# Loading and normalising a core's own rows as two tiles in an attention and ternary feed-forward kernel

## The chip, the cores and the metric

The kernel runs as one program on the 8 cores of one Trainium2 chip. Every core computes 256 of the 2048 rows of the output and nothing is exchanged between cores. The metric is the device time in microseconds of the slowest core. Engines are called as in the profile: PE is TensorE (PEld its weight loads), DVE is VectorE, ACT is ScalarE, POOL is GpSimd, SP is SyncE, which here issues all the DMA transfers.

## The reference

The reference is a pre-norm transformer block on x of shape 2 x 1024 x 256, in fp32:

```
x = x + attention(layernorm(x), W_Q, W_K, W_V, W_O)        # 16 heads of 128, causal
x = x + ternary_ffn(layernorm(x))                          # layernorm with gamma and beta, 256 -> 256, bias

attention: q, k, v = x W^T per head; scores = q k^T / sqrt(128); causal mask
           pattern = softmax(scores); out = sum over heads of (pattern v) W_O^T
ternary_ffn: scale = mean |w|; w_q = clip(round(w / (scale + 1e-5)), -1, 1); xn w_q^T + bias
```

## The kernel before

**Tiling.** Each core owns 256 rows of one sequence: 32 rows of every block of 128 ("granules", eight of them, 0 to 7). It needs all 1024 rows of its sequence as keys. The 16 heads run in four groups G of four heads. One granule with four heads gives a tile of 4 x 32 = 128 query rows, so a group has eight score tiles `("s", g, G)`, of 128 to 1024 columns, as the mask is causal.

**Algebra.** Keys are never projected: `qk` is q times W_K, so scores are `qk` times the normalised rows themselves. In the same way `u` is the softmax times the normalised rows, `z` is `u` times W_V, and `o` adds z times W_O to the residual `acc`.

**Precision.** Every fp32 operand is split in a high and a low part of type fp32r, and each product is three matmuls: high x high, low x high, high x low. ACT writes the high part (a copy), DVE or POOL subtracts it from the original to make the low part. So a projection waits first for a high part, then, half way, for a low part.

**Order.** Each engine works through a list of its own, written out at the top of the file: `TENSOR`, `SCALAR`, `VECTOR`, `GPSIMD`, `SYNC` (lines 39 to 123). Engines meet only at semaphores. An item that is not ready holds up everything behind it in its engine's list. The PSUM ring has four banks, so a job of PE waits until the job four places before it was taken by DVE (line 845).

**The head of the kernel**, up to the first score tile, has these items for the first group:

- `("warm", n)` (line 886): n small bf16 matmuls of 128 x 128 whose result nobody reads.
- `("x", p)`: p = 0 to 3 are pairs of 128 key rows, p = 4 (named `OWN`) is the pair of tiles with the core's own 256 rows. In `SYNC` it is a transfer of 256 KB, in `VECTOR` `("stat", p)` are the statistics of two tiles (lines 1033 and 1037), in `SCALAR` `("std", p)` is a logarithm and an exponential (lines 931 and 937), then the rows are scaled, `("rows", p)`, on DVE (line 1049) or, after a shift `("rstd", p)` made by DVE (line 1043), on POOL (line 586). In `TENSOR` `("x", p)` turns the rows by four transposes (line 664) into one ring bank, in `SCALAR` and `VECTOR` the bank is split into high and low (lines 979 and 1065).
- `("q", pair, 0)`: q of two heads, 12 matmuls; needs the own rows turned and W_Q. The W_Q and W_K of the first group come as two halves each, `("load", "q", 0, pair)`, with a high part on ACT (`("high", ...)`, line 925) and a low part on POOL (`("low", ...)`, line 567).
- `("qk", k, 0)`: four jobs of 6 matmuls; needs q of its pair, high and low, and W_K.
- `("mask",)` on DVE (line 994) makes the causal mask from `positions`, which SP loads with `("pos",)`. The first `("max", g, 0)` needs it.
- `("xnh", p)` and `("xn", p)` on POOL split the unturned rows for `u`.

After the head come the score tiles, each with a maximum on DVE (line 1004), an exponential on ACT (line 911) and a transpose on DVE (line 1017) whose result goes by DMA (`wave`) to the layout that `u` needs; ACT (`hip`, line 919) and POOL (`lop`, line 560) split it.

The order in which the head's items stand before, on PE and on SP:

```
TENSOR: warm 70, x 4, warm 7, x 1, q 1, q 0, qk 3, qk 2, x 0, qk 0, qk 1, x 2, warm 6, x 3, then scores 1, 5, 7, 6
SYNC:   x 4, x 1, q half 1, q half 0, k half 1, x 0, x 2, k half 0, x 3, positions, v, o, q of group 1, ...
```

## Time and profile before

| | |
|---|---|
| median of 3 runs | 176.37 us (176.0 to 177.13) |
| profiled execution | 176.0 us |
| its span, slowest core (core 5) | 174.1 us (all cores: 173.2 to 174.1) |
| granted TensorE clock, mean per core | 0.996 to 1.000 |
| busy: PE, PEld, DVE, ACT, POOL | 167.0, 153.8, 103.5, 98.8, 115.1 us |
| DMA moved | 22.97 MB, mean 132 GB/s |

The time of an execution is that of the slowest core: its span from the first to the last instruction, and 1.9 us around it. A share of busy time is an average over stages; the stages are the head (loading, normalising, the first projections), the long middle with four groups of scores, and the end with the feed-forward part and the stores.

### The profile page before, as it was taken

The page shows a single profiled execution, that of the slowest core. Times are in us where ns is not written, and L with a number is a line of the kernel's source. Part 1 is how long each engine was busy: PE and PEld are TensorE (multiplying, and loading weights), DVE is VectorE, ACT ScalarE, POOL GpSimd, SP SyncE. Part 2 cuts the span into 40 slices and gives each one's busy share as a digit, 9 for nine tenths or more (in the row PEclk, how much of TensorE's full clock was granted, in tenths as well). Part 3 has the DMA queues.
Part 4 walks back from the last instruction along what each step waited for, and adds up shares of the span by engine and source line. Part 5 has one row for each costly group of instructions (what it writes and reads, how often), then busy time and mean ns, then how long its engine had stood idle before and what let it go on. Part 6 is the DMA issues. An engine that isn't in the chain of part 4 may idle for free.

```text
span 174.1 us, 3101 instructions; the slowest of 8 cores (173.2 to 174.1 us)
## 1 busy us (share of the span) xinstructions
PE 167.0 (96%) x1110; PEld 153.8 (88%) x1110; DVE 103.5 (59%) x219; ACT 98.8 (57%) x182; POOL 115.1 (66%) x80
## 2 busy tenths in 40 slices
PE   5997999999999999999999999999999999999982
PEld 5996879999998988999988889999988999889971
DVE  2579976896667474876567543746711465312584
ACT  3388776698884147669645244787433459411231
POOL 5269999999998005557995023999996458960230
PEclk9999999999999999999999999999999999999999
DMA  6997306279926970798402643996343334300001
GB/s 136 286 277 233 112 2 188 80 239 209 228 46 190 305 187 4 169 211 210 128 9 64 171 106 83 211 211 216 113 108 76 72 77 137 120 0 0 0 4 60
DMA packets 13071, 22.97 MB, mean 132 GB/s; under 512 B 5632, under 2 KB 6656, under 8 KB 13056
## 3 DMA queue, kind: packets, MB, share of 16 engines
q1 hardware_dynamic: 13056, 22.77, 48.9%
q8 instruction: 9, 0.15, 0.4%
q14 instruction: 6, 0.05, 0.1%
HBM read 12.26 MB, written 0.28 MB: 72 GB/s over the span
## 4 chain that ended last, share of the span: by engine, by line
PE 88%; DVE 8%; ACT 1%; issue 1%; POOL 0%; DVEq 0%; POOLq 0%
PE ring L670 53%; PE scores L670 28%; PE scores L886 4%; PE ring L745 2%; DVE qk L1065 1%; DVE stats L1033 1%; DVE xT L1065 1%; DVE qT L1067 1%; DVE mask L994 1%; DVE own_norm L1105 1%; DVE acc L1098 1%; PE ring L875 1%; DVE shift L1043 1%; DVE mv L1037 0%; ACT ownT L979 0%
## 5 line engine op out<-in xcount | busy, mean ns | idle before, releaser
L560 POOL TENSOR_TENSOR pT<-pT 128x1024 fp32r<-128x1024 f32 (+1 forms) x20 | 46.6, 2352 | 29.8 <-ACT pT L919 29.8
L670 PE MATMUL scores<-xT,qk 128*128 128x512 f32 (+3 forms) x288 | 55.2, 344 | 0.2 <-ACT turn L911 0.2
L670 PE MATMUL ring<-pT,xn 128*128 128x512 f32 (+3 forms) x288 | 54.3, 344 | 0.0
L670 PEld LDWEIGHTS ring<-pT,xn 128*128 128x128 f32 x288 | 47.7, 188 | 6.4
L670 PEld LDWEIGHTS scores<-xT,qk 128*128 128x128 f32 x288 | 46.2, 189 | 5.3 <-issue 0.3
L1004 DVE CUSTOM_DVE_ANT_0 scores<-scores,mask 128x256 f32<-128x256 f32 (+7 forms) x32 | 24.4, 764 | 15.8 <-PE scores L670 15.1
L911 ACT ACTIVATE turn<-scores,negmax 128x256 f32<-128x256 f32 (+7 forms) x30 | 21.5, 719 | 19.6 <-DVE negmax L1004 19.3
L1065 DVE TENSOR_TENSOR uT<-ring,uT 128x512 fp32r<-128x512 f32 x16 | 11.0, 688 | 25.9 <-ACT uT L979 25.9
L1017 DVE STREAM_TRANSPOSE turn<-turn 128x768 f32<-128x768 f32 (+7 forms) x26 | 20.0, 780 | 7.4 <-ACT turn L911 7.2
L979 ACT ACTIVATE uT<-ring 128x512 fp32r<-128x512 f32 x16 | 9.5, 595 | 24.2 <-PE ring L670 24.1
L919 ACT ACTIVATE pT<-pT 128x1024 fp32r<-128x1024 f32 (+1 forms) x20 | 20.4, 1032 | 0.5 <-DMA pT<-turn 0.5
L670 PE MATMUL ring<-qT,wk_s 128*128 128x256 f32 x96 | 13.8, 288 | 1.1 <-DVE qT L1067 1.1
L670 PEld LDWEIGHTS ring<-qT,wk_s 128*128 128x128 f32 x96 | 12.3, 190 | 1.6 <-DVE qT L1067 1.3
L567 POOL TENSOR_TENSOR wq_s<-wq_raw,wq_s 128x1024 fp32r<-128x1024 f32 (+1 forms) x5 | 9.8, 1961 | 5.5 <-ACT wq_s L925 5.3
L670 PE MATMUL ring<-ownT,wq_s 128*128 128x256 f32 x96 | 12.6, 284 | 0.0
L670 PE MATMUL ring<-uT,wv_s 128*128 128x256 f32 x96 | 12.6, 284 | 0.0
L979 ACT ACTIVATE qk<-ring 128x512 fp32r<-128x512 f32 x16 | 9.5, 600 | 5.3 <-PE ring L670 4.8
L670 PEld LDWEIGHTS ring<-ownT,wq_s 128*128 128x128 f32 x96 | 12.0, 191 | 0.1
L670 PEld LDWEIGHTS ring<-uT,wv_s 128*128 128x128 f32 x96 | 12.0, 192 | 0.0
L567 POOL TENSOR_TENSOR wk_s<-wk_raw,wk_s 128x1024 fp32r<-128x1024 f32 (+1 forms) x5 | 9.8, 1965 | 2.9 <-ACT wk_s L925 2.8
L1065 DVE TENSOR_TENSOR qk<-ring,qk 128x512 fp32r<-128x512 f32 x16 | 10.6, 684 | 1.6 <-ACT qk L979 1.3
L886 PE MATMUL scores<-ident_b 128*128 128x128 bf16 x83 | 7.5, 273 | 1.9 <-POOL ident_b L543 1.9
(111 smaller groups left out, 195.3 us busy)
## 6 DMA issues: line engine op xcount, KB each, us to landing
pT<-turn SPq DMA_DIRECT2D x48, 128.0 KB, 2.3
pT<-turn SPq DMA_DIRECT2D x48, 64.0 KB, 2.4
wv_raw<-in_stream SPq DMA_DIRECT2D x4, 512.0 KB, 3.9
wo_raw<-in_stream SPq DMA_DIRECT2D x4, 512.0 KB, 6.0
keys_raw<-inv_rows SPq DMA_DIRECT2D x4, 512.0 KB, 6.1
wq_raw<-in_stream SPq DMA_DIRECT2D x3, 512.0 KB, 6.6
wk_raw<-in_stream SPq DMA_DIRECT2D x3, 512.0 KB, 4.5
keys_raw<-in_stream SPq DMA_DIRECT2D x4, 256.0 KB, 5.2
```

What stands on the lines that cost most here:

```text
L560: pool.tensor_tensor(chunk(half, LO, c, G), f32(chunk(half, LO, c, G)), f32(chunk(half, HI, c, G)), ALU.subtract).then_inc(plo_ready, 1)
L567: pool.tensor_tensor(lo, raw, f32(hi), ALU.subtract).then_inc(w_ready[which] if pair is None else w_half[which][pair], 1)
L670: mm = pe.matmul(dst, stationary(a), moving(m), start=(first and i == 0), stop=(last and i == len(kinds) - 1), skip_group_check=True)
L745: mm = pe.transpose(dst[:, at * P:(at + 1) * P], tile, ident[:, :])
L875: mm = pe.matmul(dst[:, at:at + D], affine_r[:, a, x, kd:kd + 1].broadcast_to([P, P]), wf_s[:, kd, :], start=(at == 0 and i == 0), stop=(i ...
L886: pe.matmul(scores[:, 1, BANK:BANK + P], ident_b[:, :], ident_b[:, :], start=True, stop=True)
L911: act.activation(where, columns, ACT.Exp, bias=negmax[:, n % 2:n % 2 + 1], scale=-1.0, accum_out=rowsum[:, G, g:g + 1]).then_inc(probs_rea ...
L919: act.activation(chunk(half, HI, c, G), f32(chunk(half, LO, c, G)), ACT.Copy).then_inc(phi_ready, 1)
L979: ins = act.activation(hi, src, ACT.Copy, scale=1.0 if scale is None else scale)
L1004: dve.tensor_tensor_reduce(out=tile, in0=tile, in1=mask[:, S - granule_end(g):S], scale=-1.0, scalar=FAR, op0=ALU.add, op1=ALU.min, accum_ ...
L1017: dve.transpose(turned_probs(g), turned_probs(g)).then_inc(flip_ready, 1)
L1065: ins = dve.tensor_tensor(lo, src, f32(hi), ALU.subtract)
```

## The change

The pair of own rows, `p = 4`, becomes two items, 7 and 8, of one tile of 128 rows each, with a transfer of 128 KB, statistics, deviation and scaling of their own: tile 0 (item 7) is scaled by DVE, tile 1 (item 8) by ACT. The transposes stay one job `("x", 4)` in one bank, but take tile 0 first and then tile 1, and wait for each by itself. In SBUF the two halves of the first W_Q now lie one after the other (`raw_part`), so that each half is 2 KB in a row per partition; before, it was two pieces of 1 KB.

All five lists are ordered anew. In the head: 40 small matmuls stand in front (70 before), then x 4, 11 small ones, q 0, 14 small ones, x 0, q 1, the four qk, x 1, x 3, x 2, and scores 0, 3, 7, 6. SP loads the own tiles, q half 0, x 0, positions, q half 1, x 3, k half 0, x 1, k half 1, x 2. The mask stands on DVE before the low part of x 4. The low part of q half 1 moves from POOL to DVE, the scaling of rows 1 from DVE to POOL, and the split of W_O of the first group from ACT and POOL to POOL alone. Further back, the sum of the feed-forward weights stands earlier, two low parts of z move from POOL to DVE, and at the end the two tiles change places.

```diff
 TENSOR = (
-    ("warm", 70), ("x", 4), ("warm", 7, 1), ("x", 1), ("q", 1, 0), ("q", 0, 0), ("qk", 3, 0), ("qk", 2, 0), ("x", 0),
-    ("qk", 0, 0), ("qk", 1, 0), ("x", 2), ("warm", 6, 2), ("x", 3), ("s", 1, 0), ("s", 5, 0), ("s", 7, 0),
+    ("warm", 40), ("x", 4), ("warm", 11, 1), ("q", 0, 0), ("warm", 14, 2), ("x", 0), ("q", 1, 0), ("qk", 1, 0),
+    ("qk", 0, 0), ("qk", 2, 0), ("qk", 3, 0), ("x", 1), ("x", 3), ("x", 2), ("s", 0, 0), ("s", 3, 0), ("s", 7, 0),
 ...
 SCALAR = (
-    ("std", 4), ("std", 1), ("high", "q", 0, 1), ("x", 4), ("high", "q", 0, 0), ("x", 1), ("high", "k", 0, 1),
+    ("std", 8), ("std", 7), ("rows", 8), ("high", "q", 0, 0), ("x", 4), ("high", "q", 0, 1), ("std", 0),
+    ("high", "k", 0, 0), ("q", 0, 0), ("std", 3), ("x", 0), ("std", 1), ("high", "k", 0, 1), ("q", 1, 0),
 ...
 VECTOR = (
-    ("stat", 4), ("stat", 1), ("rows", 4), ("rows", 1), ("x", 4), ("x", 1), ("stat", 0), ("stat", 2), ("rstd", 0),
-    ("q", 1, 0), ("q", 0, 0), ("rstd", 2), ("stat", 3), ("qk", 3, 0), ("qk", 2, 0), ("rstd", 3), ("x", 0),
-    ("qk", 0, 0), ("qk", 1, 0), ("x", 2), ("mask",), ("max", 1, 0), ("x", 3), ("max", 5, 0), ("flip", 5, 0),
+    ("stat", 8), ("stat", 7), ("rstd", 8), ("rows", 7), ("stat", 0), ("mask",), ("x", 4), ("low", "q", 0, 1),
+    ("rstd", 0), ("stat", 3), ("stat", 1), ("rstd", 3), ("q", 0, 0), ("x", 0), ("stat", 2), ("rstd", 1), ("q", 1, 0),
+    ("qk", 1, 0), ("rstd", 2), ("qk", 0, 0), ("qk", 2, 0), ("qk", 3, 0), ("x", 1), ("max", 0, 0), ("x", 3), ("x", 2),
 ...
 GPSIMD = (
-    ("clear", 1), ("low", "q", 0, 1), ("low", "q", 0, 0), ("low", "k", 0, 1), ("xnh", 1), ("rows", 0),
+    ("clear", 1), ("low", "q", 0, 0), ("rows", 0), ("low", "k", 0, 0), ("rows", 3), ("low", "k", 0, 1), ("rows", 1),
+    ("rows", 2), ("xnh", 1), ("xnh", 2), ("xnh", 3), ("xn", 3), ("low", "q", 1), ("low", "k", 1), ("xnh", 0),
+    ("xn", 1), ("xn", 2), ("xn", 0), ("split", "v", 0), ("low", "q", 2), ("split", "o", 0), ("low", "k", 2),
 ...
 SYNC = (
-    ("x", 4), ("x", 1), ("load", "q", 0, 1), ("load", "q", 0, 0), ("load", "k", 0, 1), ("x", 0), ("x", 2),
+    ("x", 8), ("x", 7), ("load", "q", 0, 0), ("x", 0), ("pos",), ("load", "q", 0, 1), ("x", 3), ("load", "k", 0, 0),
+    ("x", 1), ("load", "k", 0, 1), ("x", 2), ("load", "v", 0), ("load", "o", 0), ("load", "q", 1), ("load", "k", 1),
 ...
+OWN_ROWS = (7, 8)
 ...
+        def raw_part(which, pair):
+            if which == "q" and pair is not None:
+                return wq_raw[:, pair, :].rearrange("p (k c) -> p k c", k=KD)
+            return weight_part(RAW[which], which, pair)
 ...
-                    if p == OWN:
-                        sp.dma_start(acc[:, :, :], block_of(item, OT)).then_inc(x_in[p], 16)
+                    if p in OWN_ROWS:
+                        t = OWN_ROWS.index(p)
+                        sp.dma_start(acc[:, t:t + 1, :], block_of(item, 1)).then_inc(x_in[p], 16)
 ...
+            def turn_own_rows(dst):
+                for j, p in enumerate(OWN_ROWS):
+                    wait_rows(pe, p)
+                    for kd in range(KD):
+                        mm = pe.transpose(dst[:, (OT * kd + j) * P:(OT * kd + j + 1) * P],
+                                          own_norm[:, j, kd * P:(kd + 1) * P], ident[:, :])
+                return mm
```

## Rows read from the trace of the kernel before

**Rows 1.** The page: busy us, share of the span and instructions of one engine.

```profile
PE 167.0 (96%) x1110; PEld 153.8 (88%) x1110; DVE 103.5 (59%) x219; ACT 98.8 (57%) x182; POOL 115.1 (66%) x80
```

**Rows 2.** Four stretches of the span: length, busy time by engine, granted clock, DMA.

```profile
0.00:18.86 18.86, 15.74 (x152) 15.12 (x152) 12.53 (x40) 11.83 (x26) 12.43 (x24) 1.00 0.83 234
18.86:22.09 3.23, 3.06 (x22) 2.62 (x20) 2.97 (x7) 2.27 (x5) 3.15 (x4) 1.00 0.10 39
22.09:168.20 146.11, 146.11 (x933) 134.82 (x934) 84.67 (x164) 83.55 (x148) 98.57 (x53) 1.00 0.47 124
168.20:174.10 5.90, 2.11 (x11) 1.25 (x9) 3.34 (x11) 1.10 (x4) 0.96 (x2) 1.00 0.13 44
```

**Rows 3.** Chain of work that ended last: start us, us, what.

```profile
1.87 6.48 PE scores L886 x70
...
19.62 1.06 DVE mask L994
```

**Rows 4.** Timeline of DVE in the head: start us, us, what, idle before.

```profile
3.43 0.75 DVE L1033 BATCH_NORM_STATS2 stats<-acc 128x6 f32<-128x256 f32 x2 [2.40 <-DMA acc<-in_stream]
...
5.37 0.71 DVE L1049 TENSOR_SCALAR own_norm<-acc,mv,rstd 128x256 f32<-128x256 f32 x2
...
9.46 0.69 DVE L1065 TENSOR_TENSOR ownT<-ring,ownT 128x512 fp32r<-128x512 f32 x1 [2.58 <-ACT ownT L979]
...
11.08 0.74 DVE L1033 BATCH_NORM_STATS2 stats<-keys_raw 128x6 f32<-128x256 f32 x2
...
12.02 0.72 DVE L1033 BATCH_NORM_STATS2 stats<-keys_raw 128x6 f32<-128x256 f32 x2
...
13.52 1.27 DVE L1067 SCALAR_TENSOR_TENSOR qT<-ring,qT 128x512 fp32r<-128x512 f32 x2
14.71 0.15 DVE L1043 SCALAR_TENSOR_TENSOR shift<-mv,rstd 128x2 f32<-128x2 f32 x1
```

**Rows 5.** Timeline of PE in the head, core 5.

```profile
8.18 0.61 PE L664 MATMUL ring<-ident,own_norm 128*128 128x128 f32 x4
...
9.48 3.15 PE L670 MATMUL ring<-ownT,wq_s 128*128 128x256 f32 x24
12.46 0.67 PE L670 MATMUL ring<-qT,wk_s 128*128 128x256 f32 x4
14.25 1.22 PE L670 MATMUL ring<-qT,wk_s 128*128 128x256 f32 x8 [1.12 <-DVE qT L1067]
15.31 0.60 PE L664 MATMUL ring<-ident,keys_raw 128*128 128x128 f32 x4
15.66 1.91 PE L670 MATMUL ring<-qT,wk_s 128*128 128x256 f32 x12
17.41 0.60 PE L664 MATMUL ring<-ident,keys_raw 128*128 128x128 f32 x4
```

**Rows 6.** Timeline of ACT in the head, core 5.

```profile
6.02 0.61 ACT L925 ACTIVATE wq_s<-wq_raw 128x512 fp32r<-128x512 f32 x1
```

**Rows 7.** Timeline of POOL in the head, core 5.

```profile
6.71 1.29 POOL L567 TENSOR_TENSOR wq_s<-wq_raw,wq_s 128x512 fp32r<-128x512 f32 x1 [3.33 <-ACT wq_s L925]
...
13.70 1.09 POOL L586 TENSOR_SCALAR keys_raw<-keys_raw,rstd,shift 128x256 f32<-128x256 f32 x2
```

**Rows 8.** Small matmuls by stretch: PE busy (number that touch it), PEld, granted clock, DMA.

```profile
4.00:5.00 1.00, 1.00 (x12) 1.00 (x11) 1.00 0.44 102
...
6.00:7.00 1.00, 1.00 (x12) 1.00 (x11) 1.00 1.08 367
7.00:8.00 1.00, 1.00 (x21) 1.00 (x19) 1.00 1.08 330
```

**Rows 9.** Core 7, the DMA issued third: KB, us from issue to landing.

```profile
wq_raw<-in_stream SPq DMA_DIRECT2D x1, 256.0 KB, 6.0
```

**Rows 10.** Timelines of POOL and PE in the middle, core 5.

```profile
53.25 2.41 POOL L560 TENSOR_TENSOR pT<-pT 128x1024 fp32r<-128x1024 f32 x1
...
54.12 4.79 PE L670 MATMUL ring<-pT,xn 128*128 128x512 f32 x24
```

More of the change, by code:

```diff
@@ L99 @@
+    ("flip", 3, 3), ("u", 1, 1, 2), ("max", 4, 3), ("flip", 4, 3), ("u", 1, 0, 2), ("max", 6, 3), ("max", 7, 3),
[4 rows of a table added]
 )
 GPSIMD = (
-    ("clear", 1), ("low", "q", 0, 1), ("low", "q", 0, 0), ("low", "k", 0, 1), ("xnh", 1), ("rows", 0),
-    ("low", "k", 0, 0), ("rows", 2), ("rows", 3), ("xn", 1), ("xnh", 2), ("xn", 2), ("xnh", 0), ("low", "q", 1),
-    ("low", "k", 1), ("xn", 0), ("split", "v", 0), ("low", "q", 2), ("xnh", 3), ("xn", 3), ("low", "o", 0),
-    ("low", "k", 2), ("clear", 0), ("low", "q", 3), ("lop", 1, 1, 0), ("lop", 1, 2, 0), ("lop", 1, 3, 0),
@@ new lines @@
+    ("lop", 0, 0, 1), ("lop", 0, 1, 1), ("low", "k", 3), ("low", "v", 1), ("lop", 1, 1, 1), ("lop", 1, 3, 1),
+    ("lop", 1, 2, 1), ("lop", 1, 0, 1), ("tern",), ("lop", 0, 0, 2), ("lop", 0, 1, 2), ("low", "o", 1),
+    ("lop", 1, 1, 2), ("lop", 1, 0, 2), ("zlo", 0, 1), ("lop", 1, 3, 2), ("lop", 1, 2, 2), ("zlo", 1, 1),
+    ("low", "v", 2), ("lop", 0, 1, 3), ("lop", 0, 0, 3), ("low", "o", 2), ("lop", 1, 0, 3), ("lop", 1, 1, 3),
+    ("low", "v", 3), ("low", "o", 3), ("zlo", 0, 3), ("bias", 0), ("bias", 1),
@@ L130, in blocks @@
         if item[0] in ("x", "load"):
-            row = 2 * D if item[0] == "x" or len(item) == 4 else HEADS * D
+            row = D if item[0] == "x" and item[1] in OWN_ROWS else 2 * D if item[0] == "x" or len(item) == 4 else HEADS * D
             at[item] = n, row
@@ L208, in needs_shift @@
     def needs_shift(p):
-        return ("rows", p) not in VECTOR or p > OWN
+        return ("rows", p) not in VECTOR or OWN < p <= OWN + OT
     ln_no, steps = {}, 0
@@ L290, in attention_ffn @@
         one, zero, eps, unused = consts[:, 0:1], consts[:, 1:2], consts[:, 2:4], consts[:, 4:5]
-        x_in = [sem(f"x{p}_in") for p in range(OWN + 1)]
+        x_in = {p: sem(f"x{p}_in") for p in (*range(OWN), *OWN_ROWS)}
         pos_in, small_in, wf_in = sem("pos_in"), sem("small_in"), sem("wf_in")
@@ L563, in low_weights @@
             def low_weights(which, G, pair=None):
-                raw, hi, lo = (weight_part(ap, which, pair) for ap in (RAW[which], parts_of(which, G)[:, HI], parts_of(which, G)[:, LO]))
+                raw = raw_part(which, pair)
+                hi, lo = (weight_part(parts_of(which, G)[:, part], which, pair) for part in (HI, LO))
                 pool.wait_ge(w_hi, weight_no[(which, G) if pair is None else (which, G, pair)])
@@ L658, in turn_rows @@
                     pe.wait_ge(probs_ready, len(tile_no))
-                rows = [own_norm[:, t % OT, :] if p == OWN else rows_of(t) for t in ln_tiles(p)]
+                rows = [rows_of(t) for t in ln_tiles(p)]
                 n = len(rows)
@@ L1019, in low_weights @@
             def low_weights(which, G, pair=None):
-                raw, hi, lo = (weight_part(ap, which, pair) for ap in (RAW[which], parts_of(which, G)[:, HI], parts_of(which, G)[:, LO]))
+                raw = raw_part(which, pair)
+                hi, lo = (weight_part(parts_of(which, G)[:, part], which, pair) for part in (HI, LO))
                 dve.wait_ge(w_hi, weight_no[(which, G) if pair is None else (which, G, pair)])
@@ L1194 @@
             if item[0] == "x":
-                rows = own if 2 * item[1] * P == S else x[b, 2 * item[1] * P:2 * (item[1] + 1) * P]
-                mine[n:n + P * row] = rows.reshape(2, P, D).transpose(1, 0, 2).reshape(-1)
+                p = item[1]
+                rows = own.reshape(2, P, D)[OWN_ROWS.index(p)] if p in OWN_ROWS else x[b, 2 * p * P:2 * (p + 1) * P]
+                mine[n:n + P * row] = rows.reshape(-1, P, D).transpose(1, 0, 2).reshape(-1)
         in_maps.append({**shared, "stream": mine, "positions": positions})
```

96 lines of the change are left out of this document (49 added, 47 removed), and 38 rows, old and new, of tables (SCALAR, TENSOR, VECTOR).

## The prediction

> **What bounds the kernel now.** I read the page first: PE is busy for 167.0 of 174.1 us [rows 1]. A share is an average, so next the busy time by stretch [rows 2]: from 22.09 to 168.20 us PE is busy for all of 146.11 us. There only less matmul work could shorten the kernel, and the change takes no product away. The last 5.90 us, a chain through both own tiles, keep their structure with the tiles exchanged. What is left is the head, up to the first score tile at 18.86 us. PE looks busy there too (15.74 us), but 83 small matmuls that nobody reads are part of it. The real work, by its starts [rows 5], is 5 jobs of four transposes at about 0.45 (8.18 to 8.63 is one, the next small matmuls begin there), 2 q jobs at 1.49 (9.48 to 12.46) and 4 qk jobs at 0.88 (15.66 to 17.41): 2.2 + 3.0 + 3.5 = 8.7 us. So some 10 us of the 18.86 are not real work. As the same real work stands ahead of the first score tile before and after, **the time of that tile is the whole question**: a microsecond there is one of the span, as long as the middle stays dense.
>
> The chain of waits says what holds the head [rows 3]: 6.48 us of the 70 small matmuls, then pieces of DVE up to the mask. The DVE timeline shows why [rows 4]: the own rows are scaled at 5.37 + 0.71 = 6.08, PE turns them only at 8.18, when the small matmuls are through [rows 5], and DVE stands idle for 2.58 us until 9.46. From then on it is the bound; PE waits 1.12 us for the low part of q [rows 5].
>
> **The change, part by part.** All is worked out on core 5, the slowest.
>
> *Small matmuls.* Of 70, 40 stay in front. In a microsecond at the slow pace 12 touch the window [rows 8], about 9.3 of them start in it; forty take about 4.3 us, from 1.87 to 6.2. The 25 others stand where PE would wait anyway: 11 while ACT splits the own rows, 14 before x 0. They cost nothing as long as those waits last (else 25 at the fast pace of about 0.058, from x21 in a microsecond of which some 17 start in it, 1.4 us).
>
> *Own rows as two tiles.* Now the rows are ready 2.65 us after DVE sees the transfer (3.43 to 6.08) [rows 4]. With two tiles in turn, half of the statistics (half of the pitch 12.02 - 11.08 = 0.94) and half of the scaling (0.35) leave the path, as ACT scales the one tile and DVE the other: 0.8 less, 5.3. Against it stand an additional logarithm and exponential on ACT and a second transfer whose landing I don't see apart; bound 6.1, no gain. Either way it is there when the forty end at 6.2, so its own worth is nothing and the small matmuls decide. Then four transposes (0.61 fast, up to 1.0 slow) and the high part (0.61, by the like copy [rows 6]) give 7.4 to 7.9 for q 0, which now starts at 9.48 [rows 5].
>
> *The new chain.* The next late thing is x 0, since it stands ahead of q 1 on PE's list and needs six steps of DVE first. I count from the moment S when x 0 has landed and DVE is free (5.3 to 6.1): statistics 0.94, mask 1.06 [rows 3], low part of the own rows 0.64 (1.27 for two such [rows 4]), low part of q half 1 0.64 (moved here from POOL, where it takes 1.29 [rows 7]), shift 0.15: 3.4. POOL scales rows 0: 1.09 [rows 7], with hops 1.15. Then PE without a break: x 0 0.45, q 1 1.49, four qk 3.5, x 1, x 3 and x 2 1.35: 6.8. The first score tile starts at S + 11.4. Beside it DVE has, from S to the low part of the last qk, four statistics 3.8, mask 1.06, nine low parts 5.6 and four shifts 0.6: 11.0, less than the 11.4 and hidden; it becomes late if S is not its only gap. ACT and POOL stand behind these two: POOL's moved scaling of rows 1 (1.09) sits where it waited 3.33 us, and is done by S + 9.5.
>
> *S* is unknown. x 0 is now the last part of the first 768 KB; before, that was the transfer issued third, which took 6.0 us on core 7 [rows 9], so landed at 7.6 (issued at 1.6), while on core 5 it had landed by 6.02 [rows 6]. It was one of the halves in 1 KB pieces, behind a dip of the rate (102 GB/s from 4 to 5 us, 367 later [rows 8]). Whether 2 KB pieces take the dip away no row shows. Ends: 7.6 (nothing gained) and 5.3 (landed before DVE is free). There is a floor besides: the low part of the own rows needs their high part, at 7.9 on a core whose pace rises as late as here (x12 up to 7.0, x21 after [rows 8]), and 0.94 + 1.06 lie ahead of it, so S counts as 5.9 at least on such a core. I take 6.1, nearest to core 5, with the piece size worth a little.
>
> **Sum.** 6.1 + 11.4 = 17.5 against 18.86: 1.35 us less. Against it I set 0.15 for hops, bank waits and the first scores: 1.2. The profiled execution, 176.0 (174.1 and 1.9 around it), becomes 174.8; it stands 0.37 under the median of 176.37, so on that scale **175.2**.
>
> *The middle.* Ahead of its first `lop`, POOL gets the high part of W_O's split (at most 2.41, as a subtraction of the same 1024 columns [rows 10]) and rows 1 (1.09), and loses one low part of 1.29: 2.2 more at most. Its last `lop` of group 0 ends at 53.25 + 2.41 = 55.66, and the low product that needs it starts two thirds into the 4.79 from 54.12, at 57.3 [rows 10]: 1.6 us of cover. At the worst 0.6 us of waiting; I take nothing, as a copy should be shorter than the subtraction, and keep 0.6 for the range.
>
> **Rivals.** *One, the transfers really get faster* (0.22): whole pieces fill the dip, x 0 is there at 5.3 on every core and the pace of PE has risen by 6. First score tile at 5.3 + 11.4 = 16.7, 2.1 us less: 174.3. For it speaks the dip, which comes when the first 1 KB pieces are due; against it that cores with a late rise keep the floor of 5.9.
>
> *Two, the chain stays as long as it was* (0.18): on one core x 0 lands as late as the third transfer of core 7, S = 7.6, first scores at 19.0, 0.15 later than now: 176.5. For it speaks that the place in the order is the same; against it that core 7 itself did not lose by it before, as the small matmuls lay over the wait.
>
> *Three, slower: PE stays slow* (0.10). The granted clock reads 1.00 throughout, yet the small matmuls go from x12 to x21 per microsecond at about 7.0 [rows 8], a factor of two by their starts, as between 1.2 and 2.4 GHz, and till then PE was never idle. After the forty, PE has gaps: before q 0, before its low products, before x 0. If on one core the rise comes only after q 1, x 4, q 0, x 0 and q 1 (4 us) take twice as long; about 1 us of it lies in the waits, 3 remain, less the 1.2 gained: 178.2. It decides from the point where the pace has not risen when q 0 starts, at 7.9. The Trainium skill's page "TensorE: Matmul & The Clock Gate", section "Part 1: The HAM clock gate", says that the half rate is the default and that sustained activity releases it; it speaks against fewer small matmuls in front, and by it the time would be this rival's wherever the gaps count as idleness. By the rows above the trace agrees on the two rates; that gaps hold it down no row shows: the wait of 1.12 us at 13 us is followed by q and qk jobs at the same pace [rows 5].
>
> **How the numbers follow.** My forecast (gain 0.5 to 1.7) has 0.50. A measurement of this kernel can tell about 1% from no change, 1.76 us. Faster by more needs under 174.6: rival one and the edge of the forecast, 0.24. Slower by more needs over 178.1: rival three, 0.11 with what I don't see. Within 1%: 0.65. The range reaches from 173.9 (rival one and a little) to 176.9 (rival two with part of the 0.6 in the middle); rival three is left out.
>
> **What would show it.** Right: first score tile at 17.2 to 18 us on the slowest core, q 0 at 7.4 to 7.9, DVE gap before the low part of the own rows gone, PE without idle time from there to 168. Wrong in S: x 0's statistics on DVE start after 7. Wrong in the count: PE waits for x 0 or q 1 beyond S + 4.6. Rival three: first q matmuls at the pace of the slow rows. The middle: PE waits for POOL between 40 and 60 us. If the first score tile comes early and the time does not, the prediction's basis, a dense middle, is wrong.

## The result and the profile after

The changed kernel takes 1.0088 times the time of the one before (95% interval 1.0063 to 1.0113): about 177.7 us against 176.2, where 175.2 was forecast, with 176.9 as the upper end. The ratio counts only executions in which no cores were held at a lower clock throughout, five of the changed kernel here. The profiled one took 178.78 us. PE is busy 0.9 us longer than in [rows 1]; the page (busy us, share of the span and instructions by engine):

```profile
PE 167.9 (95%) x1092; PEld 154.3 (87%) x1092; DVE 107.0 (60%) x221; ACT 99.1 (56%) x184; POOL 114.9 (65%) x80
```

Spans and mean granted clock by core show that the cores are no longer alike (before: 173.2 to 174.1):

```profile
core 0: 177.0 us, clock 0.977
core 1: 174.4 us, clock 1.000
core 2: 173.9 us, clock 1.000
core 3: 176.3 us, clock 0.990
core 4: 175.9 us, clock 0.990
core 5: 174.7 us, clock 0.996
core 6: 174.4 us, clock 0.995
core 7: 173.9 us, clock 0.996
```

Before and after, the span of a core comes apart into four terms: the start of the first score tile, 151.3 us in which PE is busy (151.2 to 151.5 on the 16 cores), the idle time of PE between the first scores and its last matmul, and 2.9 to 3.1 us behind that matmul. So two numbers decide a core: the start of the first score tile, and **the rest** behind it (the span less that start), 155.0 to 155.4 us before.

| | forecast | after, core 2 | after, core 0 |
|---|---|---|---|
| x 4 turned | 6.2 | 6.12 | 5.62 |
| q 0 starts | 7.4 to 7.9 | 7.86 | 6.96 |
| S, x 0 has landed | 6.1 | 6.72 | 6.75 |
| x 0 turned | S + 4.55 | 11.33 (S + 4.61) | 13.00 (S + 6.25) |
| first scores | S + 11.4 = 17.5 | 18.06 (S + 11.34) | 21.61 (S + 14.86) |
| rest behind them | 155.2 | 155.84 | 155.38 |

**Core 0.** The chain of work that ended last (start us, us, what) begins with a transfer, where it began with the small matmuls [rows 3]:

```profile
3.05 7.25 DMA wq_raw<-in_stream
10.32 0.64 ACT wq_s L947
10.98 0.69 DVE wq_s L1046
11.85 1.10 POOL keys_raw L598 x2
13.00 1.11 PE ring L686 x4
14.11 3.85 PE ring L692 x18
```

The transfer is q half 1. Its high part on ACT, its low part on DVE and then the scaling of rows 0 on POOL stand one behind the other, and PE turns x 0 last. The timelines of DVE and ACT in the same stretch show that both engines stood idle for it, DVE first for the positions (start us, us, what; the bracket is the idle time before, and what ended it). DVE no longer waits for the own rows' high part as in [rows 4]; its gap has moved behind them:

```profile
8.29 0.29 DVE L1016 TENSOR_SCALAR mask<-positions 128x128 bf16<-128x128 f32 x1 [0.48 <-DMA positions<-in_positions]
8.49 0.69 DVE L1088 TENSOR_TENSOR ownT<-ring,ownT 128x512 fp32r<-128x512 f32 x1
10.98 0.69 DVE L1046 TENSOR_TENSOR wq_s<-wq_raw,wq_s 128x512 fp32r<-128x512 f32 x1 [1.80 <-ACT wq_s L947]
```

```profile
10.32 0.63 ACT L947 ACTIVATE wq_s<-wq_raw 128x512 fp32r<-128x512 f32 x1 [3.42 <-DMA wq_raw<-in_stream]
```

PE's timeline has the two gaps that follow, before the low products of q 0 and before x 0:

```profile
6.96 1.62 PE L692 MATMUL ring<-ownT,wq_s 128*128 128x256 f32 x8
9.23 0.74 PE L692 MATMUL ring<-ownT,wq_s 128*128 128x256 f32 x4 [0.66 <-DVE ownT L1088]
9.81 0.95 PE L908 MATMUL scores<-ident_b 128*128 128x128 bf16 x14
13.00 1.11 PE L686 MATMUL ring<-ident,keys_raw 128*128 128x128 f32 x4 [2.23 <-POOL keys_raw L598]
```

Then the clock comes back down. In three stretches of this core (length, busy time of PE, PEld, DVE, ACT and POOL, granted clock, DMA) the granted clock falls to 0.50, that is 1.2 GHz; the record has it at 0.5 from 11.89 on, for 6.8 us:

```profile
10.00:12.00 2.00, 0.77 (x14) 0.59 (x11) 1.02 (x3) 1.45 (x4) 0.15 (x1) 0.97 1.05 318
12.00:14.00 2.00, 1.00 (x5) 1.00 (x6) 1.93 (x9) 1.31 (x4) 2.00 (x3) 0.50 1.02 303
...
18.00:20.00 2.00, 2.00 (x16) 2.00 (x16) 1.06 (x4) 1.85 (x5) 0.90 (x2) 0.82 0.90 258
```

Against the forecast core 0 is 4.1 us late at the first scores: 0.65 in S, 1.70 from S to x 0, and 1.76 at the low pace behind it (8.61 instead of 6.85). Cores 3 and 4 show the same with 3.4 us at 0.5.

The other executions left no trace, but the mean clock of each core is on record. In the profiled executions of this case a core whose clock fell in the head has a mean of 0.977 to 0.990, every other core 0.993 or more. By that mark at least one core fell in each of the five counted executions of the changed kernel, and the slowest core was each time one that fell. Of the 71 counted executions of before that were timed beside the kernels below, 5 have such a core.

**Core 2** had no such fall. Its first scores come 0.46 earlier than before (18.52), and still it ends no earlier (173.9 against 173.6). Two timelines, PE's and then POOL's, show where that went:

```profile
36.53 0.64 PE L692 MATMUL ring<-ownT,wq_s 128*128 128x256 f32 x4
38.14 1.22 PE L692 MATMUL ring<-ownT,wq_s 128*128 128x256 f32 x8 [0.97 <-POOL wq_s L579]
```

```profile
35.67 2.41 POOL L579 TENSOR_TENSOR wq_s<-wq_raw,wq_s 128x1024 fp32r<-128x1024 f32 x1
```

PE waits for the low part of W_Q's group 2 in the product `("q", 0, 2)`, 0.50 to 0.98 us on every core. Before, on the same core, the product began at 38.40, when POOL had had that low part since 32.96 + 2.41 = 35.37:

```profile
38.40 3.04 PE L670 MATMUL ring<-ownT,wq_s 128*128 128x256 f32 x24
```

```profile
32.96 2.41 POOL L567 TENSOR_TENSOR wq_s<-wq_raw,wq_s 128x1024 fp32r<-128x1024 f32 x1
```

### The profile page after: what moved, and what is told of

Its sections match the earlier page's. It is cut to its first block, busy times and chain, and to the rows that moved or that the text cites. A ratio compares the mean times of both kernels' runs of the same rounds, so it can differ in the third digit from the quotient of the medians.

```text
span 177.0 us, 3070 instructions; the slowest of 8 cores (173.9 to 177.0 us)
## 1 busy us (share of the span) xinstructions
PE 167.9 (95%) x1092; PEld 154.3 (87%) x1092; DVE 107.0 (60%) x221; ACT 99.1 (56%) x184; POOL 114.9 (65%) x80
## 4 chain that ended last, share of the span: by engine, by line
PE 76%; POOL 13%; DMA 4%; DVE 3%; SPq 1%; issue 1%; ACT 1%; DVEq 0%
PE ring L692 52%; PE scores L692 22%; DMA wq_raw<-in_stream 4%; POOL xn L592 3%; POOL wq_s L579 3%; POOL xn L588 2%; POOL wv_s L566 1%; POOL wk_s L579 1%; PE ring L767 1%; POOL keys_raw L598 1%; POOL wv_s L563 1%; PE ring L686 1%; DVE own_norm L1128 1%; DVE acc L1121 1%; PE ring L897 1%
## 5 line engine op out<-in xcount | busy, mean ns | idle before, releaser
L571 POOL TENSOR_TENSOR pT<-pT 128x1024 fp32r<-128x1024 f32 (+1 forms) x20 | 47.2, 2376 | 18.1 <-ACT pT L941 18.0
L1026 DVE CUSTOM_DVE_ANT_0 scores<-scores,mask 128x128 f32<-128x128 f32 (+7 forms) x32 | 24.3, 766 | 17.9 <-PE scores L692 17.7
L933 ACT ACTIVATE turn<-scores,negmax 128x128 f32<-128x128 f32 (+7 forms) x30 | 21.6, 719 | 21.4 <-DVE negmax L1026 21.3
L692 PE MATMUL ring<-ownT,wq_s 128*128 128x256 f32 x96 | 15.1, 306 | 1.4 <-DVE ownT L1088 0.7
L692 PEld LDWEIGHTS ring<-ownT,wq_s 128*128 128x128 f32 x96 | 13.4, 207 | 2.2 <-POOL wq_s L579 1.0
L692 PEld LDWEIGHTS ring<-qT,wk_s 128*128 128x128 f32 x96 | 13.0, 207 | 0.0
L579 POOL TENSOR_TENSOR wv_s<-wv_raw,wv_s 128x1024 fp32r<-128x1024 f32 x3 | 7.2, 2400 | 6.9 <-ACT wv_s L947 6.9
L579 POOL TENSOR_TENSOR wq_s<-wq_raw,wq_s 128x1024 fp32r<-128x1024 f32 (+1 forms) x4 | 8.5, 2132 | 3.1 <-ACT wq_s L947 3.1
```

The costliest lines, as they stand in the source:

```text
L571: pool.tensor_tensor(chunk(half, LO, c, G), f32(chunk(half, LO, c, G)), f32(chunk(half, HI, c, G)), ALU.subtract).then_inc(plo_ready, 1)
L579: pool.tensor_tensor(lo, raw, f32(hi), ALU.subtract).then_inc(w_ready[which] if pair is None else w_half[which][pair], 1)
L692: mm = pe.matmul(dst, stationary(a), moving(m), start=(first and i == 0), stop=(last and i == len(kinds) - 1), skip_group_check=True)
L933: act.activation(where, columns, ACT.Exp, bias=negmax[:, n % 2:n % 2 + 1], scale=-1.0, accum_out=rowsum[:, G, g:g + 1]).then_inc(probs_rea ...
L1026: dve.tensor_tensor_reduce(out=tile, in0=tile, in1=mask[:, S - granule_end(g):S], scale=-1.0, scalar=FAR, op0=ALU.add, op1=ALU.min, accum_ ...
```

## Experiments

The theories: **A**, gaps of PE bring the clock down, and that sets the time. **B**, the head of every core waits for q half 1's transfer, and the clock is a by-product. **C**, POOL's late low part costs every core in the middle. D to G came up on the way and stand in the expectations. All results in one table; "first scores" is the mean of the 8 cores (lowest to highest), "rest" the mean of what lies behind, "fell" the cores whose clock went back to 0.5 in the head; these three columns are those of the profiled execution.

| kernel | ratio to before (95% interval) | first scores | rest | fell |
|---|---|---|---|---|
| before | 1 | 18.59 (18.19 to 18.89) | 155.14 | none |
| after | 1.0088 (1.0063 to 1.0113) | 19.28 (18.06 to 21.61) | 155.79 | 0, 3, 4 |
| e1_fill | 1.0118 (1.0076 to 1.0160) | 19.13 (18.76 to 19.52) | 156.21 | none |
| e2_front70 | 1.0098 (1.0066 to 1.0129) | 19.18 (18.63 to 20.20) | 156.02 | none |
| e3_order | 1.0065 (1.0043 to 1.0087) | 18.87 (18.39 to 19.51) | 156.01 | none |
| e4_mid | 1.0089 (1.0057 to 1.0120) | 19.07 (18.48 to 21.16) | 155.56 | 5, 6 |
| a0_again | 1.0106 (1.0077 to 1.0135) | 19.19 (18.48 to 20.93) | 155.99 | 5 |
| e7_pos | 1.0088 (1.0032 to 1.0144) | 18.35 (17.16 to 19.10) | 155.95 | none |
| e5_both | 1.0055 (1.0033 to 1.0077) | 18.95 (18.05 to 19.85) | 155.37 | none |
| e8_all | 1.0055 (1.0033 to 1.0076) | 18.65 (17.76 to 19.57) | 155.99 | none |
| b1_front40 | 0.9989 (0.9964 to 1.0013) | 18.06 (17.65 to 18.71) | 155.13 | none |
| b2_halves | 0.9999 (0.9983 to 1.0016) | 18.59 (17.87 to 19.26) | 155.07 | none |
| b3_parts | 1.0085 (1.0056 to 1.0114) | 19.08 (18.42 to 20.49) | 155.07 | none |
| e6_one_pair | 1.0072 (1.0044 to 1.0099) | 18.52 (18.09 to 19.42) | 156.04 | none |
| d1_two_loads | 1.0012 (1.0000 to 1.0024) | 19.04 (18.85 to 19.26) | 155.19 | none |
| e9_fit | 1.0013 (0.9998 to 1.0029) | 17.87 (17.37 to 18.59) | 156.11 | none |
| c1_x0_third | 1.0057 (1.0042 to 1.0072) | 18.49 (18.18 to 18.90) | 155.43 | none |

By the clock of the cores a core fell in 5 of 5 counted executions of after, 2 of 2 of a0_again, 5 of 6 of e4, 8 of 10 of b3, 4 of 7 of e7, 4 of 8 of e6, 1 of 7 of e1, 1 of 10 of b1 and 1 of 4 of c1, and in none of e2, e3, e5, e8, e9, b2 and d1. Where a kernel has both kinds, those with a fall are longer in the mean: 178.53 against 176.98 us in e7, 178.17 against 177.43 in e4, 178.00 against 177.43 in e6, 177.99 against 177.45 in b3. So a fall has a price, and the ratios above contain it.

### e1_fill and e2_front70: more small matmuls

e1_fill:

```diff
-("q", 0, 0), ("warm", 14, 2), ("x", 0)
+("q", 0, 0), ("warm", 38, 2), ("x", 0)
```

> The changed kernel with one edit: 38 small matmuls instead of 14 between q 0 and x 0, so about 1.4 us more of work nobody reads in the place where PE waits (0.5 to 2.5 us by core). Theory A (the gaps before x 0 and in q 0 make the TensorE clock fall to half on some cores, 0, 3 and 4 in the profile, and that sets the time): no core shows a granted clock of 0.5 between 8 and 20 us, the slowest first score tile comes at 19 to 20 us instead of 21.6, slowest span about 175.5, time 0.5 to 1% below the changed kernel's 177.7, about that of before. Theory B (only the late transfer of q half 1 holds the head, the clock is a by-product without weight): the clock may stay up, but the first score tile stays at 21 to 22 us on the cores with late transfers and the time at 177.7 or above, as the cores with short gaps lose up to 0.9 us.

e2_front70:

```diff
-("warm", 40), ("x", 4)
+("warm", 70), ("x", 4)
```

> The changed kernel with 70 small matmuls in front instead of 40, as before the change; all else as changed. Theory A: x 4 comes 1.5 to 2 us later, so the gap before x 0 shrinks from up to 2.5 to under 1 us; the clock does not fall, slowest first score tile at 19 to 20 us, time about 176.5 to 177. If instead the number in front only sets when the clock rises (my rival three as I wrote it): the same as theory A. Theory B: x 0 is held by the transfer anyway, first score tile and time stay as in the changed kernel, 177.7.

In neither did the clock fall in the profiled execution, and neither was faster. Both bring a cost of their own: in e1 the fill costs the cores whose gap was short, in e2 x 4 is turned at 7.2 to 8.4 instead of 5.6 to 6.8. So to keep the clock up does not win the time back, as B said; what the fall costs by itself these two do not tell. In e2 one core kept a gap as long as those ahead of a fall. PE's timeline of core 7, and its stretch of 13 to 15 us at clock 1.00:

```profile
13.33 0.66 PE L686 MATMUL ring<-ident,keys_raw 128*128 128x128 f32 x4 [2.33 <-POOL keys_raw L598]
```

```profile
13.00:15.00 2.00, 1.67 (x14) 1.67 (x15) 1.97 (x7) 1.60 (x6) 1.88 (x3) 1.00 0.98 268
```

### e3_order: x 0's chain ahead of what waits for q half 1

In ACT's list, then in DVE's:

```diff
-("x", 4), ("high", "q", 0, 1), ("std", 0)
+("x", 4), ("std", 0), ("high", "q", 0, 1)
...
-("mask",), ("x", 4), ("low", "q", 0, 1), ("rstd", 0), ("stat", 3)
+("x", 4), ("rstd", 0), ("mask",), ("low", "q", 0, 1), ("stat", 3)
```

> The changed kernel with another order on two engines, no work added or removed: on ACT the deviation of rows 0 stands ahead of the high part of q half 1, on DVE the low part of the own rows and the shift of rows 0 stand ahead of the mask and of the low part of q half 1. So x 0 no longer waits for the transfer of q half 1. Theory A and B both: x 0 is turned at about 10 to 10.5 us instead of 11.2 to 13.0, PE's gap before it is under 0.6 us, the clock does not fall. Then the first score tile stands at 17 to 18 us on every core (18.1 to 21.6 now), slowest span 173.5 to 174.5, time 175.5 to 176.2 with the gap of 0.9 us at q 2 still there. If q 1 then waits for its low part as long as x 0 did, the gain stays under 1 us and the clock falls as before: 177.

x 0 came at 10.5 to 12.2 (11.2 to 13.0 after) and no clock fell in any execution, so B's link holds. With no work added, 1.0065 is what is lost without falls, though its interval overlaps that of after. The first scores gained nothing beyond the falls: 18.87 in the mean, where the cores without a fall had 18.43 in after and 18.95 in a0_again, since PE then runs into the next transfers. Its timeline on core 2 has x 0 without a gap, then waits for two low parts of W_K, the first of them behind k half 0, which landed at 11.20:

```profile
10.64 0.66 PE L686 MATMUL ring<-ident,keys_raw 128*128 128x128 f32 x4
...
13.28 2.40 PE L692 MATMUL ring<-qT,wk_s 128*128 128x256 f32 x12 [0.31 <-POOL wk_s L579]
16.02 1.84 PE L692 MATMUL ring<-qT,wk_s 128*128 128x256 f32 x10 [0.35 <-POOL wk_s L579]
```

### e4_mid: the product q 0 2 two jobs later

In PE's list, and the same order in ACT's and DVE's:

```diff
-("qk", 1, 1), ("q", 0, 2), ("t", 1, 0), ("qk", 2, 1), ("q", 1, 2)
+("qk", 1, 1), ("t", 1, 0), ("qk", 2, 1), ("q", 0, 2), ("q", 1, 2)
```

> The changed kernel with one job moved on PE, ACT and DVE: the first q job of group 2 stands behind the turning of probabilities t 1 and the third qk of group 1 instead of ahead of them, as POOL's low part of W_Q comes about 1 us after PE gets there. Theory C (POOL's late low part costs every core 0.5 to 1.0 us in the middle and takes away what the head gains): PE's idle time at that job goes from 0.8 to 1.0 us to under 0.1, spans fall by 0.5 to 1.0 on all cores, time about 176.8. Against it (the wait only moves to the next job that needs POOL): idle time appears elsewhere between 36 and 60 us and the time stays at 177.7.

C holds: on the four cores that neither fell nor waited elsewhere the rest is 155.2 to 155.4, back at before's, where 155.84 stood after. Two others waited 0.64 and 0.90 us at score tiles from 45 to 53 us. Two cores fell, and the slowest of them (176.2) set the time; the one execution without a fall took 177.43.

### a0_again and e7_pos: the changed kernel once more, and the positions last

a0_again has no edit. e7_pos, in SP's list and then in DVE's:

```diff
-("x", 0), ("pos",), ("load", "q", 0, 1), ("x", 3)
+("x", 0), ("load", "q", 0, 1), ("x", 3)
...
-("x", 2), ("load", "v", 0)
+("x", 2), ("pos",), ("load", "v", 0)
...
-("stat", 0), ("mask",), ("x", 4)
+("stat", 0), ("x", 4)
...
-("x", 1), ("max", 0, 0)
+("x", 1), ("mask",), ("max", 0, 0)
```

> The changed kernel once more, unedited, so that its edits can be compared with it on one chip. Its profiled run before showed first scores between 18.06 and 21.61 by core, three cores with their clock back at 0.5, and x 0 turned at 11.2 to 13.0. Theory A (gaps bring the clock down, and that sets the time): again one to three cores at 0.5 for 3.4 or 6.8 us, and the core that ends last is one of them; ratio 1.005 to 1.012. Theory B (q half 1's transfer holds the head of every core, the clock is a by-product): low q half 1 on VectorE begins at 8.5 to 11.0 and rows 0 on GpSimd right behind it on every core, whether the clock falls there or not; the same ratio. Theory C (the late low part of W_Q's group 2 takes 0.5 to 1.0 us in the middle): the wait ahead of the product q 0 2 is between 0.5 and 1.0 us on every core.

> The transfer of the positions is issued behind x 2's instead of ahead of q half 1's, and VectorE's mask stands just ahead of the first maximum; the rest as in the changed kernel. Theory B: q half 1 lands some 0.9 us earlier (7.6 to 9.4 instead of 8.55 to 10.3), x 0 is turned at 10.4 to 12.1, the first scores come 0.5 to 0.9 us earlier on cores that waited for nothing else, and the slowest span is 174.0 to 176.0 (about 176.5 to 177.2 in all). Theory A: the gap ahead of x 0 shortens by as much, so that fewer cores fall to 0.5; where none falls, the same time. A third theory (D: the head is bound by all the bytes up to the last rows, not by one piece): x 0 comes earlier, but qk 0, qk 1 and qk 2 then wait for K and for x 2, whose landings (12.5 to 13.9) stay, and the first scores stay within 0.3 us of where they were.

Unedited, one core of eight fell, with 176.5, and the others were at 174.3 to 175.5, so without that core the time would have been 1.0 us less and still above before. In e7 q half 1 landed at 8.76 in the mean (9.51 in a0_again), the first scores came 0.84 earlier (0.60 against the seven cores without a fall) and no clock fell in the profiled execution, as B said. The time followed where no core fell: 176.83 to 177.13 in three executions, where I had put 176.5 to 177.2. The four with a fall took 178.35 to 178.85, which makes the interval wide. The rest stayed at 155.95, now with 0.33 us at `s 7 0`, behind the mask that I had moved.

### e5_both and e8_all: the edits together

e5_both is e3 and e4 together; e8_all adds e7.

> The order edit of e3_order (std 0, rstd 0 and mask ahead of what waits for q half 1) and the middle edit of e4_mid (t 1 0 and qk 2 1 ahead of q 0 2) together. e3 alone gave 177.54 with first scores at 18.4 to 19.5 and no fall of the clock, but still 0.92 to 0.97 us at q 0 2; e4 alone took that wait to 0.15 but left two cores that fell to 0.5. If the middle wait costs every core what it shows (C) and the falls come from the gap ahead of x 0 (A), the two gains add: spans 0.8 us below e3's, slowest about 174.6 to 174.9, 176.6 to 177.0 in all, ratio 1.002 to 1.005. If the wait only moves on to the next product in the middle, the time stays at e3's 177.5.

> e5_both with the positions' transfer behind x 2's and the mask just ahead of the first maximum. Theories B and C together: x 0 at 10.0 to 11.5, first scores at 17.5 to 18.8, the wait at q 0 2 below 0.2, slowest span 173.0 to 174.0, 175.2 to 176.4 in all, ratio 0.995 to 1.002. Theory D (the last rows bound the head): first scores at 18.3 to 19.2 as in e3, and no better than e5_both within 0.2 us.

Both 1.0055. The wait at q 0 2 was gone in both and no clock fell in any execution, but the first scores stayed at 18.95 and 18.65: on core 2 of e8 x 0 was turned at 9.67, and then q 1 waited 1.17 us for the same q half 1, which landed at 10.70. There, taking q half 1 off x 0's way only hands the wait to q 1. On the other seven cores PE waits 0.2 to 0.4 us at a time between x 0 and the first scores, mostly for low parts of W_K. D is right in that part.

### b1_front40, b2_halves, b3_parts: the named parts in the old orders

b1 is before with `("warm", 40)` for 70. b2 is before with `raw_part` (contiguous halves). b3 is the changed code, with both parts and the two own tiles, in before's five lists, of which SP's, DVE's and ACT's change:

```diff
-("x", 4), ("x", 1), ("load", "q", 0, 1)
+("x", 8), ("x", 7), ("x", 1), ("load", "q", 0, 1)
...
-("stat", 4), ("stat", 1), ("rows", 4)
+("stat", 8), ("stat", 7), ("rstd", 8), ("rows", 7), ("stat", 1)
...
-("std", 4)
+("std", 8), ("std", 7), ("rows", 8)
```

> The kernel before with 40 small matmuls in front of x 4 where it has 70; its orders, its one transfer of own rows and its W_Q in 1 KB pieces stay. Theory A (fewer small matmuls let gaps in, and the clock comes down): x 4 at 6.1 to 6.8 instead of 7.2 to 8.2, then gaps, one or more cores back at 0.5 for 3.4 us, time above 177.5. Theory E (the loss sits in the new order of transfers and jobs, not in the count): no fall, since the old order has x 1 and q half 1 landed by 7.6 when PE comes to them; q 1 starts at 7.4 to 8.2 and the first scores come 0.7 to 1.5 us earlier than before (17.2 to 18.0), 174.7 to 175.7, ratio 0.991 to 0.997. A third: the chain on VectorE from the low part of x 4 on is bound by later transfers (x 3 lands at 11.4 to 13.1), and first scores and time stay within 0.3 us of before.

> The kernel before with the two halves of the first W_Q one after the other, so that they come in 2 KB pieces; nothing else. Its x 4 waits for the 70 small matmuls anyway. If the piece size speeds the queue up (the first rival of the prediction): x 0, x 2 and x 3 land 0.3 to 1 us earlier than before (10.2, 10.8 and 12.5 in the mean of the cores), the time stays at 176.2 as the landings are covered. If not: landings within 0.3 us of before. Time in both cases within 0.2 per cent of before.

> The three named parts of the change alone (own rows as two tiles, contiguous halves, forty in front), in the old orders of all five lists: x 1 behind the own tiles in the queue, then q half 1, q half 0, k half 1, x 0. Theory E (the new orders lose): as b1_front40, first scores at 17.0 to 18.0, no fall of the clock, no wait at q 0 2, 174.5 to 175.7. Theory A (forty in front alone brings the falls): one to three cores at 0.5 for 3.4 us, over 177.5. If the two tiles are worth something beside b1, x 4 comes earlier than in b1_front40; my prediction says it does not.

Forty in front lose nothing: a fall in one of ten executions (177.51), first scores 0.53 us earlier in the mean, a time that can't be told from before. The piece size does nothing: the third transfer lands at 6.96 in b2, at 6.62 before, the last x at 12.93 and 12.47. **The two own tiles lose about one per cent** (b3 against b1). In eight of b3's ten executions a core fell, but the two others, 177.32 and 177.59, lose as well. What the second transfer does shows in the DMA rate by microsecond (last column, GB/s), here for core 6 of b1 and then of b3 (columns as in the stretches above):

```profile
3.00:4.00 1.00, 1.00 (x13) 1.00 (x11) 0.28 (x1) 0.00 (x0) 0.39 (x2) 1.00 1.78 283
4.00:5.00 1.00, 1.00 (x12) 1.00 (x11) 0.96 (x6) 0.20 (x1) 0.00 (x0) 1.00 0.35 23
```

```profile
3.00:4.00 1.00, 1.00 (x13) 1.00 (x11) 0.58 (x3) 0.00 (x0) 0.39 (x2) 1.00 1.35 57
4.00:5.00 1.00, 1.00 (x12) 1.00 (x11) 0.69 (x4) 0.86 (x4) 0.00 (x0) 1.00 0.79 123
```

Both have a dip, on all 8 cores, b3 one microsecond earlier. In b1 two transfers of 256 KB land ahead of it (3.65 and 4.53 in the mean) and the third at 7.07; in b3 two of 128 KB (3.22 and 3.72), and the third, x 1, at 6.11. x 1 was the second and there at 4.53. PE's timeline of core 6 of b3 then waits for rows 1:

```profile
9.06 0.66 PE L687 MATMUL ring<-ident,keys_raw 128*128 128x128 f32 x4 [1.38 <-DVE keys_raw L1073]
```

### e6_one_pair: the changed orders with one pair

The changed lists with `("x", 4)`, `("stat", 4)`, `("rows", 4)`, `("std", 4)` for the two tiles, in before's code with contiguous halves. In this kernel the low part of q half 1 is subtracted from columns in the old layout; its size and waits are the same, but the numbers of that half are not the reference's.

> The changed kernel's orders, forty and halves, but the own rows as one pair again: one transfer of 256 KB, statistics of the pair, both tiles scaled on VectorE. If the two tiles have a worth of their own, x 4 comes later than the 5.6 to 6.8 of the changed kernel by 0.5 to 1.0 us, and PE waits for it behind the forty. By the prediction (own worth nothing) x 4 comes within 0.3 us. In either case x 0's gap should be as long or shorter, since x 0 waits for q half 1 and not for x 4, so the first scores and the time are within 0.3 per cent of the changed kernel's (177.0 to 178.3).

x 4 came at 5.75 to 6.48: the two tiles gain nothing. q half 0, now second, landed at 4.69 instead of 5.80, yet PE can't use it earlier. The loss stays, 1.0072, with a fall in four of eight executions, from the waits for x 0 (0.50 to 0.98) and at q 0 2 (0.93 to 0.99).

### d1_two_loads: one transfer as two

Against before; DVE waits for both halves:

```diff
-sp.dma_start(acc[:, :, :], block_of(item, OT)).then_inc(x_in[p], 16)
+for half in (slice(0, P // 2), slice(P // 2, P)):
+    sp.dma_start(acc[half, :, :], block_of(item, OT)[half]).then_inc(x_in[p], 16)
```

> The kernel before with the transfer of the own rows issued as two, of 64 partitions each, in pieces of 2 KB as before; statistics, scaling, 70 small matmuls and orders stay. Theory F (what is issued third lands behind the dip, whatever its size): x 1, third now, lands at 5.5 to 6.7 where it landed at 4.4 to 5.2; statistics 1 stand ahead of the own rows' scaling on VectorE, so x 4 and x 1 come later, q 1 starts 0.5 to 1.5 us later on some cores, first scores 18.8 to 20, ratio 1.004 to 1.010. Theory G (the 1 KB pieces or the work by tile are the cause): x 1 lands within 0.3 us of before, and the time is before's within 0.3 per cent.

x 1 landed at 5.95 in the mean (4.71 before), with pieces of 2 KB: it is the number of transfers, F. DVE's timeline of core 3 shows the wait:

```profile
6.73 0.75 DVE L1034 BATCH_NORM_STATS2 stats<-keys_raw 128x6 f32<-128x256 f32 x2 [1.81 <-DMA keys_raw<-in_stream]
```

The first scores came 0.45 us later, but the time grew by 0.12 per cent only, less than I expected, as the 70 small matmuls still stand over most of the delay. With 40 in front (b3) that cover is gone; no run has the two halves alone with 40 in front. The Trainium skill's page "DMA: Bandwidth & Descriptors", section "Rules for kernel authors", advises one transfer over all partitions rather than two for disjoint halves of them; this run agrees, with 1.24 us for what is queued next.

### e9_fit: all the waits found, taken away at once

The lists of e8_all with the own rows as one pair, and q half 1's low part from the new layout.

> The changed orders and forty in front with the own rows as one pair again, std 0 and rstd 0 ahead of what waits for q half 1, the positions behind x 2, the mask ahead of the first maximum, and t 1 0 and qk 2 1 ahead of q 0 2. If the waits found are the whole loss: first scores at 17.3 to 18.3, no fall of the clock, no wait over 0.3 us in the middle, slowest span 173.0 to 174.0, 175.2 to 176.2 in all, ratio 0.994 to 1.000. If the transfers up to k half 1 (landing at 11.8 to 13.3) hold qk 2 whatever the order: first scores at 18.0 to 19.3 as in e8_all, 176.5 to 177.2, ratio 1.002 to 1.006.

1.0013: nearly all of the loss is gone. The first scores come at 17.87, close to the forecast's 17.5 and 0.72 earlier than before. No core fell in any execution. But the rest is 156.11, 0.97 more than before, so nothing is gained. On every core 0.33 us of it is `s 7 0`, behind the late mask, and 0.15 is qk 2 1; on cores 5 and 6, the slowest with 175.0, scores at 45 to 53 us wait for the exponential, as this wait row of core 5 shows (us in total, times, longest):

```profile
PE scores L676 <- ACT turn L917: 1.2, 3, 0.6
```

### c1_x0_third: x 0 third in b1's order

Against b1, in SP's list and in DVE's; besides, ACT has x 4 ahead of the high part of q half 1, and POOL rows 0, 2 and 3 ahead of xnh 1:

```diff
-("x", 4), ("x", 1), ("load", "q", 0, 1), ("load", "q", 0, 0), ("load", "k", 0, 1), ("x", 0)
+("x", 4), ("x", 1), ("x", 0), ("load", "q", 0, 1), ("load", "q", 0, 0), ("load", "k", 0, 1)
...
-("rows", 1), ("x", 4), ("x", 1), ("stat", 0), ("stat", 2), ("rstd", 0), ("q", 1, 0)
+("rows", 1), ("stat", 0), ("x", 4), ("x", 1), ("stat", 2), ("q", 1, 0), ("rstd", 0)
```

> b1_front40 (the kernel before with 40 in front) with x 0 issued third, ahead of the W_Q halves, its statistics in the gap that VectorE has ahead of the low part of x 4, and rows 0, 2 and 3 on GpSimd ahead of the split of x 1. In b1 VectorE has no pause from 10.1 on, where x 0 has landed, up to the first scores at 18.06 in the mean, so 0.9 us of statistics brought forward should come off. If so: first scores at 17.0 to 17.9, slowest span 172.5 to 173.3, 174.6 to 175.5 in all, ratio 0.992 to 0.997. If W_Q's half 1, which now lands some 0.9 us later (8.0), holds q 1 instead: PE waits for it up to 1 us longer, first scores within 0.3 us of b1, ratio 0.997 to 1.002.

Slower than b1, and slower than I had put even the rival. q half 1 landed at 7.75, 0.7 later than in b1, and PE's waits on core 3 are these:

```profile
PE ring L670 <- POOL wk_s L567: 0.8, 1, 0.8
PE ring L670 <- POOL wq_s L567: 0.6, 1, 0.6
...
PE ring L670 <- ACT wq_s L925: 0.5, 1, 0.5
```

Two are for the weights of q 1; the first (in the product begun at 14.83) is for the low part of k half 0. Two more executions of c1, 179.13 and 181.72 us, are not in its ratio; cores fell in them too (mean clocks of 0.976 to 0.984). No version here beats before by more than can be measured; b1_front40 comes nearest.

## Why the prediction was wrong

**What bounds the kernel: right, but for one condition.** The start of the first scores and the idle time behind them account for every span of the two kernels, with 151.3 us of PE's work between. The condition "as long as the middle stays dense" did not hold: the sign I had set for that, first scores that come early while the time does not, was met on core 2.

**Small matmuls: right.** x 4 at 5.6 to 6.8, q 0 at 6.9 to 8.1; b1 shows that forty alone cost nothing.

**Own rows: right in the new order, but the price was looked for in the wrong place.** x 4 gained nothing from two tiles (e6). I bounded the second transfer by its own landing. Its cost falls on what is third in the queue: 1.24 us in d1, and in b3 about a per cent of the time in all, with the falls that came with it.

**S: too early by 0.84 us.** x 0 had landed at 6.56 to 7.58, 6.94 in the mean, not 6.1. Of my two ends, 5.3 and 7.6, I took the value near core 5's landing; over the cores of before the third transfer landed at 5.7 to 7.6, and its mean, 6.62, would have given 18.0.

**The new chain: the step that failed.** The sum has "low part of q half 1 0.64" as work of DVE. That work waits for a transfer, a wait that I put at nothing, as I never set the transfer beside the chain: q half 1 is issued behind x 0 and the positions and landed at 8.55 to 10.30, so that DVE could begin only at 9.3 on core 2 and at 10.98 on core 0. On the five cores without a fall the total from S to the first scores was nevertheless 11.2 to 11.6, as forecast, by two errors that cancel: the mask took 0.25 to 0.38 us where I had 1.06, and the wait for q half 1 filled what it left (0.75 us idle on core 2). (The nine low parts of 0.64 in the sum beside it make 5.8, not 5.6, which changes nothing.) Where the transfer came at 9.35 to 10.30 x 0 was 0.8 to 1.7 us later than forecast, and the mark I had set, "beyond S + 4.6", was passed. These three cores are the ones that fell, and core 0, the slowest, set the time: 1.70 us of this wait and 1.76 at the low pace behind it. e3, e7 and e8 show the link by moving it.

**The middle: the wrong place.** I compared POOL with PE at the first `lop` and took 0. The work that was late was POOL's low part of W_Q's group 2, which on core 2 ends 2.7 us later than before (38.08 against 35.37) for a product that PE reaches 1.9 us earlier (36.53 against 38.40). Ahead of it POOL's new list has rows 1 (1.10), xnh 3 (1.04) and xn 3 (1.29) and lacks the low part of q half 1 (1.29). It cost 0.50 to 0.98 us on every core; e4 took it away and the rest fell to before's on the cores that saw no other wait.

**Rival three: right in kind, too cheap in chance, wrong in place.** PE did not stay slow: the record has its clock at 1.00 from 5.1 to 7.1 us on. It fell back, beside the gaps around x 0, on three cores of the profiled execution and on one of a0_again, and the slowest span (177.0 and 176.5) was each time that of a core that fell; by the clock of the cores it was so in all seven counted executions of the two. But e3, e5 and e8, in which no core fell, still lose 0.55 to 0.65 per cent, so the rival's mechanism is a part and not the whole cause. The Trainium skill's page "TensorE: Matmul & The Clock Gate", section "HAM oscillation — how this bites in real kernels", tells of a clock that comes down in waits for a transfer between pieces of work. The traces agree in kind, but with shorter waits than those of the page's kernel: gaps of 0.66 and 2.23 us lie on core 0 around the start of its 6.8 us at 0.5.

**Rival one fell**: b2 shows no faster transfer from whole pieces. **Rival two** came closest to the cores without a fall, 18.06 to 18.88 against its 19.0.

Together, from before to after: the 1.2 us expected in the head shrank to 0.2 on the five cores without a fall (18.43 against 18.59 in the mean) and was not there on the seven of a0_again (18.95), the middle took 0.7 back (155.83 against 155.14), and a fallen core added 1.0 us in a0_again (176.5 against 175.5) and up to 2.3 in the profiled execution of after (177.0 against 174.7). So on the cores without a fall the terms that missed are S (0.84) and the middle (0.7); on the core that set the time it is the wait for q half 1 and the low pace behind it.

## What to carry to other kernels

When a step moves up in an engine's list, ask of each instruction ahead of it which transfer it waits for, and set that transfer's place in the queue beside the chain; a duration alone is not its price. Compare every late producer with its own consumer at the new place in both lists, not one pair taken as a sample. A transfer split in two is paid by what is third in the queue, and with eight cores the slowest landing decides. Look at the clock of every core in every execution: here it told more of the falls than the one that was profiled.
